# Weight copies ahead of a ScalarE loop, two loads on another queue, and Gram products four units earlier

**Trace summary.** The page is one execution under the profiler, slowest core; times in us unless marked ns, Lnnn a source line. Parts: engine busy times, 40 slices in busy tenths (PEclk is TensorE's granted clock), DMA queues, the critical chain, the costliest instruction groups (busy, mean ns, idle before and its releaser), DMA issues.

```text
span 222.2 us, 4252 instructions; the slowest of 8 cores (216.3 to 222.2 us)
## 1 busy us (share of the span) xinstructions
PE 199.2 (90%) x1574; PEld 134.1 (60%) x1574; DVE 144.4 (65%) x327; ACT 121.9 (55%) x261; POOL 62.6 (28%) x76
## 2 busy tenths in 40 slices
PE   7798949999999898998999999899998999999990
PEld 2563743768544344553487755368767656999870
DVE  3587828666687785888873798976483450257345
ACT  2346254346898789685565655857446488303110
POOL 2066625747666673641000000100000110011003
PEclk9999975579999999999999999999999999999996
DMA  4935973020048155059000000000000001000102
GB/s 103 303 95 156 237 158 112 17 55 3 4 120 248 38 142 143 4 152 182 4 0 3 0 3 3 0 4 1 0 3 1 3 0 50 0 0 4 47 0 94
DMA packets 16088, 13.86 MB, mean 62 GB/s; under 512 B 3666, under 2 KB 14867, under 8 KB 16003
## 3 DMA queue, kind: packets, MB, share of 16 engines
q1 hardware_dynamic: 15588, 12.09, 20.3%
q0 software_dynamic: 480, 1.51, 2.5%
HBM read 6.12 MB, written 1.05 MB: 32 GB/s over the span
## 4 chain that ended last, share of the span: by engine, by line
PE 64%; DVE 15%; DMA 7%; ACT 5%; issue 5%; POOL 1%; SPq 1%; DVEq 0%; ACTq 0%
PE work L1058 27%; PE ps_o L1058 13%; PE ps_m L1058 11%; PE ps_s L1058 11%; DVE mx L798 7%; DMA x<-decT 4%; DMA oT<-wkT 3%; ACT pr L569 3%; PE work L1176 1%; DVE x L875 1%; DVE xraw L926 1%; POOL rstd L523 1%; DVE bn L860 1%; ACT turning L562 1%; PE work L1217 1%
## 5 line engine op out<-in xcount | busy, mean ns | idle before, releaser
L798 DVE TENSOR_REDUCE mx<-ps_m 128x1 f32<-128x512 f32 x128 | 85.8, 686 | 38.3 <-PE ps_m L1058 36.9
L569 ACT ACTIVATE pr<-ps_s 128x512 f32<-128x512 f32 x128 | 74.8, 599 | 42.0 <-PE ps_s L1058 40.7
L1058 PE MATMUL ps_m<-ks,qs 96*128 96x512 bf16 x128 | 52.7, 413 | 4.3 <-DVE mx L798 2.5
L1058 PE MATMUL ps_s<-qs,ks 98*128 98x256 bf16 x256 | 49.9, 278 | 3.7 <-ACT pr L569 3.3
L523 POOL TENSOR_TENSOR rstd<-ve,mhalf 128x1 f32<-128x1 f32 x16 | 8.5, 548 | 112.5 <-DVE ve L870 112.5
L1058 PE MATMUL work<-xt,wqkv 128*128 128x512 f32 (+1 forms) x60 | 28.8, 552 | 4.7 <-ACT vs L562 2.9
L1058 PEld LDWEIGHTS ps_s<-qs,ks 98*128 98x128 bf16 x256 | 17.9, 99 | 24.2 <-ACT pr L569 11.7
L1058 PE MATMUL ps_o<-pr,vs 128*17 128x256 f32 x512 | 30.7, 380 | 0.0
L1058 PEld LDWEIGHTS ps_o<-pr,vs 128*17 128x17 f32 x512 | 13.4, 97 | 14.1 <-issue 4.5
L1058 PEld LDWEIGHTS ps_m<-ks,qs 96*128 96x128 bf16 x128 | 12.9, 101 | 14.1 <-DVE mx L798 9.4
L1058 PEld LDWEIGHTS work<-xt,wqkv 128*128 128x128 f32 x60 | 14.2, 254 | 8.3 <-ACT vs L562 3.1
(11 more groups left out here) (134 smaller groups left out, 249.7 us busy)
## 6 DMA issues: line engine op xcount, KB each, us to landing
ks<-parts SPq DMA_DIRECT2D x22, 128.0 KB, 2.4
qs<-parts SPq DMA_DIRECT2D x12, 128.0 KB, 2.3
qs<-parts SPq DMA_DIRECT2D x21, 64.0 KB, 2.0
xraw<-xT SPq DMA_DIRECT2D x4, 256.0 KB, 6.0
x<-x SPq DMA_DIRECT2D x1, 1024.0 KB, 5.7
out<-x SPq DMA_DIRECT2D x4, 256.0 KB, 2.2
turning<-wup SPq DMA_DIRECT2D x1, 520.0 KB
x<-encT POOLq DMA_DIRECT2D x1, 512.0 KB, 7.2
```

What stands on the lines that cost most here:

```text
L569: nc.scalar.activation(pr[:, i % PR_RING, k % 2, 2 * (k // 2):2 * (k // 2) + 2, :], ps_s[:, k % 2, :, :], ACT.Exp, scale=float(HD) ** -0.5 ...
L798: nc.vector.tensor_reduce(mx[:, h // HC, k % 2, h % HC:h % HC + 1], ps_m[:, k % 2, :], AX_X, ALU.max).then_inc(mx_st, 1)
L1058: return nc.tensor.matmul(dst, lhsT, rhs, start=first, stop=last, skip_group_check=True)
```

**Timings so far.**

| | before |
|---|---|
| time of the profiled execution | 224.05 us |
| span of the slowest core (5) | 222.2 us |
| spans of the cores 0 to 7 | 218.2, 217.4, 219.2, 218.6, 219.2, 222.2, 219.6, 216.3 us |
| mean granted TensorE clock, cores 5 and 7 | 0.952, 0.981 |
| busy: TensorE, VectorE, ScalarE, GpSimd | 199.2, 144.4, 121.9, 62.6 us |
| one maximum on VectorE (128x512) | 0.686 us, 128 of them |
| one exponential on ScalarE (128x512) | 0.599 us, 128 of them |
| the chain that ended last | TensorE 64%, VectorE 15%, DMA 7%, ScalarE 5% |

**Task.**

```python
x = layernorm(x + attention(x))     # x (16, 512, 256); 16 heads of 16, rotary positions
x = layernorm(x + ffn(x))
# attention: q, k, v = x @ w.T; rope(q), rope(k); softmax(q k^T / 4) v; @ w_o.T
# ffn:
base = x @ W_base + b_base
h = relu(x @ W_enc[n] + b_enc[n])            # 8 experts n, 256 -> 64
recon = h @ W_dec[n] + b_dec[n]              # 64 -> 256
adp = connected_idx[argmin_n(mean((recon - x) ** 2))]   # one expert for each sequence
out = base + relu(x @ W_down[adp] + b_down[adp]) @ W_up[adp] + b_up[adp]
```

**Modification.** On the sync engine's queue (SP) the loads of the encoder and decoder weights now follow those of the other weights; they were issued by GpSimd after its share of the first stacks. ScalarE copies the high parts of the base, encoder and decoder weights, and the two parts of projection 3, ahead of its loop (they stood at units 0, 4, 5 and 6, 8). In the loop, the stores of projections 4 and 5 begin at units 10 and 12 (15 and 19), their high parts at 17 and 19 (18 and 22), their middle parts at 19 and 21 (20 and 24); the copy of the second sequence's x stands at unit 13 (15). The Gram products of the decoder start at unit 12 (16) and are read at 18 (22). VectorE forms the low part of projection 2 ahead of its loop (it stood in unit 1).

```diff
--- before.py
+++ after.py
@@ -85,9 +85,9 @@
 
 QK_AT = (-4, -3, -2, -1, 3, 6, 22, 34, 42, 53)
 V_AT = ((3, 0), (25, 26))
-GRAM_AT = 16
-
-GRAM_READ, CONSTS_AT = 22, 44
+GRAM_AT = 12
+
+GRAM_READ, CONSTS_AT = 18, 44
 RESIDUAL_AT = 48
 ADAPTERS_AT = 70
 
@@ -102,7 +102,7 @@
 
 
 WEIGHTS_LOW_AT = (24, 41, 27)
-ROPE_AT, WEIGHTS_AT, X_AT = (3, 15, 19), (0, 4, 5), 15
+ROPE_AT, X_AT = (10, 12), 13
 
 STACK_AT = (22, 33, 39, 50, 58, 67)
 
@@ -445,6 +445,8 @@
             sp.dma_start(idn[:, :], ident).then_inc(idn_in, 16)
             load_raw(sp, 1, woT)
             load_raw(sp, 2, W_base)
+            load_raw(sp, 3, encT)
+            load_raw(sp, 4, decT)
             for m in DVE_ROPE:
                 stack(sp, m, [t for t in ROWS if t not in POOL_ROWS.get(m, ())], stack_in)
 
@@ -534,8 +536,6 @@
                 low(w[:, LO, :, tok(1)], whole[:, :, tok(1)], w[:, HI, :, tok(1)], wqklo_st)
             for m, rows in POOL_ROWS.items():
                 stack(pool, m, rows, pool_stack_in)
-            load_raw(pool, 3, encT)
-            load_raw(pool, 4, decT)
             add_identity()
             pool.wait_ge(trig_in, 16 * 2)
             rotate(POOL_ROPE[0])
@@ -696,6 +696,10 @@
             for piece in range(3):
                 store_qk(3, piece)
             middle_part(2)
+            for k in range(2, len(RAW)):
+                high_weight(k)
+            high_part(3)
+            middle_part(3)
             for u in range(END):
                 if 0 <= u // UNITS - LAG < SLOTS:
                     exp(u // UNITS - LAG, u % UNITS)
@@ -711,17 +715,14 @@
                     store_wb()
                 if u == X_AT:
                     high_x(1)
-                for m, at in zip(POOL_ROPE, ROPE_AT):
-                    if m in (4, 5) and u == at:
+                for m, at in zip(POOL_ROPE[1:3], ROPE_AT):
+                    if u == at:
                         for piece in range(3):
                             store_qk(m, piece)
-                    if u == at + 3:
+                    if u == at + 7:
                         high_part(m)
-                    if u == at + 5:
+                    if u == at + 9:
                         middle_part(m)
-                for k, at in enumerate(WEIGHTS_AT):
-                    if u == at:
-                        high_weight(k + 2)
                 for m in POOL_ROPE[3:]:
                     if 0 <= u - QK_AT[m] - QK_READ < 3:
                         store_qk(m, u - QK_AT[m] - QK_READ)
@@ -1004,11 +1005,10 @@
                 dve.wait_ge(whi_st, k + 1)
                 nc.vector.tensor_tensor(w[:, LO], whole, w[:, HI].bitcast(F32),
                                         ALU.subtract).then_inc(wvolo_st, 1)
+            low_part(2)
             for u in range(END):
                 if u < UNITS * SLOTS:
                     maximum(u // UNITS, u % UNITS)
-                if u == 1:
-                    low_part(2)
                 for q in range(QUARTERS):
                     if u == maxima_at(q):
                         negate(q)
```

**Effect.** The edit saved 1.3% of the run time.

The changed kernel takes 221.10 us (median of 4 runs, 220.30 to 221.61) against 224.06 us: ratio 0.987, 95% interval 0.9833 to 0.9908. The spans of cores 0 to 7 in the profiled execution are 217.2, 218.5, 218.5, 217.4, 216.8, 217.1, 216.4 and 217.4 us. Core 5, the slowest before, gained 5.1 us (222.2 to 217.1); core 7, the fastest before, lost 1.1 us. The slowest core sets the time, and it gained 3.7 us.

The account below looks back on a forecast made before the run. Up to about 50 us, waits among TensorE, ScalarE and VectorE's maxima bind; afterwards TensorE is over 90% busy and delays are handed on. A 3.5 us earlier first exponential gives 224.1 less 3.6, 220.5 us, range 217.5 to 224.0.

Parts of the forecast that it names:

- the first wait: TensorE's 2.92 us wait for the copy of the first values shrinks by about 2 us; bank free at 28.6 to 28.9 us.
- GpSimd's rotation of projection 3: Ahead of ScalarE's loop: this, now 1.5 us earlier, and its two parts then hold ScalarE; loop starts near 28 us.
- the chain to the first exponential: Low parts of x at about 34.1 us, last part at 45, first exponential near 45.3 instead of 48.81 us.
- 5 to 6 us for the tenth and later units: Units paced by the maximum of 0.69 us, so the tenth and later ones come this much earlier.
- what the gain was put down to: Early loads and copies ahead of ScalarE's loop shorten TensorE's stall; first exponential gains 3.5 us, slowest core 3 to 4.
- its sum: Slowest core gains 3 to 4 us: 224.1 less 3.6 is 220.5 us.
- both loads run in the gap before the first stacked rows: Encoder and decoder weight loads fit ahead of the first stacked rows; no cost was given for this.
- the clock: May stay up after the shorter stall; perhaps falls during TensorE's wait before the first exponential, costing up to 1 us.
- the prediction's way to a loss: Wait before the first exponential exceeds 3 us on some core, clock falls there, time 225.5 us; chance of slower 0.10.

**Why the prediction came near, and which of its steps failed.**

**The main cause.** Two waits of TensorE stood one behind the other, and two of the edits take them away together. TensorE lost up to 2.92 us at unit 6 to a copy that stood behind the landing of the decoder weights. Ten units later it needed the stacked rows of projection 3, which the sync queue issued late, because it waited for VectorE's low part of projection 2. With the two loads moved to the sync queue and nothing else, the kernel took 223.43 us (ratio 0.9987): unit 7 came 1.1 us earlier, and TensorE stood 1.5 to 3.0 us at unit 16. With VectorE's low part of projection 2 moved ahead of its loop and nothing else, it took 222.93 us (0.9959). With both it took 221.76 us (0.9884, 0.9794 to 0.9975), all of the gain within the uncertainty; the whole change gave 221.10 us (0.987). Added to a kernel that has the early loads and ScalarE's copies ahead of its loop, the low part took the time from 223.33 to 221.28 us, with intervals that do not touch, and the mean of the eight cores' spans from 219.0 to 217.5 us; moved alone it took that mean from 219.2 to 218.9 us only, each with a standard error of 0.1 us. So the two edits help each other by more than the noise.

**Right: the first wait and its size.** The prediction put the first values' bank free at 28.6 to 28.9 us on core 5 and the wait of TensorE about 2 us shorter; it was freed at 28.6 us, and the wait went from 2.92 to 1.14 us. It named GpSimd's rotation of projection 3 as what holds ScalarE next: with those two parts back in ScalarE's loop the first values were copied from 26.1 to 28.8 us on and the wait was gone on all cores. Only the rotation itself began 0.8 us earlier on core 5 (21.96 to 21.18 us) and not 1.5 us.

**Right: the chain to the first exponential.** It put the low parts of x at 34.1 us and the first exponential near 45.3 us on core 5, a gain of 3.5 us, held by the parts of projection 5; measured are 33.94 us and 45.10 us, a gain of 3.71 us. Its 5 to 6 us for the tenth and later units were too much for most of them: on core 5 the tenth came 3.5 us earlier (33.73 to 30.28 us), unit 16 4.0 us and only unit 24 5.9 us (48.57 to 42.63 us). The chain of core 5 in the changed kernel reads (start us, us, what):

```profile
33.94 2.48 POOL xt L488 x2
...
42.71 0.73 POOL turning L516
43.46 0.43 ACT parts L562
43.89 0.07 issue
43.96 0.68 POOL turning L518
44.66 0.42 ACT parts L562
45.08 0.03 issue
45.10 0.61 ACT pr L569
```

**Failed: what the gain was put down to.** The prediction derived the gain from the early loads and ScalarE's copies alone, and no term of its sum was the stack of projection 3 or VectorE's low part. With that low part left where it was and all the rest of the change in place, the kernel took 222.36 us, 1.7 us less than before in the same rounds (224.10 us) where the whole change gave 3.0 us; with the loads and copies alone it took 223.33 us, 0.4 us less (223.76 us in the same rounds). The figure for the first exponential did not need the low part: the median over the cores is 45.0 us without it and 45.2 us with it. What it is worth in the changed kernel lies behind that point: 173.1 us to the end without it, 172.0 us with it (medians).

**Failed: "both loads run in the gap before the first stacked rows".** The gap was not free. The DMA share in 14 to 18 us went from 0.50 and 0.22 to 0.97 and 0.76 on core 5, and TensorE's wait ahead of unit 0, 0.6 to 1.6 us over the eight cores before, is 1.0 to 3.25 us; unit 0 comes 0.6 us later by medians. The Trainium skill ("DMA: Bandwidth & Descriptors", "Issuing engines are not separate DMA queues") says that DMAs started by different engines run on the same 16 DMA engines and interleave; the trace agrees, with the shares and the later unit 0 just given.

**Mis-sized: the clock.** It allowed up to 1 us for a fall ahead of the first exponential. The fall is there, on core 5 from 37.4 to 44.2 us, but TensorE begins unit 24 at 42.63 us all the same, and the first exponential, at 45.10 us, waits for ScalarE and GpSimd. On all eight cores 2.5 to 2.8 us lie between the two, where it was 0.2 us before; the prediction's way to a loss asked for more than 3 us. The first four exponentials then took 3.4 us (45.1 to 48.5) where they had taken 4.9 us before (48.8 to 53.7), with this window of core 5 before, its granted clock 0.66:

```profile
46.00:50.00 4.00, 3.66 (x16) 1.84 (x15) 2.67 (x4) 1.66 (x5) 1.11 (x3) 0.66 0.12 33
```

From the first exponential to the end core 5 needs 172.0 us instead of 173.4. The cores of the two kernels bear out that this is for the most part the clock. Before, it fell once more on seven cores between the first exponential and the last 5 us, or was still low at the exponential, and these needed 173.3 to 173.8 us; core 0, where it did not, needed 172.4 us. In the changed kernel it was back on seven cores no later than 0.3 us behind the first exponential, and they need 171.9 to 172.1 us; on core 1 it was back at 49.3 us, and that core needs 173.8 us. So that term was a gain: 1.4 us on core 5, and 1.6 us by the medians of the eight cores (173.6 to 172.0 us). The new places inside the loop do this and pay for it with a later start: without them the first exponential came at 44.0 instead of 45.2 us, the rest took 173.6 instead of 172.0 us, and the time was 221.28 instead of 221.10 us.

**Mis-sized: one core for eight.** The sum was made on core 5, the slowest in the one execution that was profiled. There it gained 5.1 us and is no longer the slowest; the mean of the eight spans fell from 218.8 to 217.4 us only, and cores 1 and 7 lost 1.1 us each. The first exponentials, 42.6 to 48.8 us before, now lie within 44.5 to 46.5 us. Over many executions the picture is the same, but the cores change parts: of 46 before, core 5 was the slowest in 11 and core 1 in 12. On average, over these 46 and the 4 of the changed kernel, the slowest span fell from 222.0 to 219.2 us and the mean of the eight from 219.2 to 217.8 us, so half of the gain is that the cores have drawn together. That the sum came within 0.6 us of the measured 3.0 us is therefore luck in part: its 3.5 us at the first exponential is that of core 5 in one execution, by medians of the eight cores that point came 0.4 us earlier, and the remainder lay in the rest of the kernel, where the prediction had put a cost.

What was not tried: a stack of projection 3 issued ahead of x and the constants, which would tell how much of the wait at unit 16 is the order of the sync queue. Open is also why the low part gives 0.4% when it is moved alone: the stack of projection 3 is then issued at 30.2 us, no earlier than the 29.7 us before.

**What to carry to other kernels.**

When a wait is removed, look for the next thing that the same engine needs some units later, on every queue that feeds it: here a stack issued in order behind a small VectorE instruction took back all that early loads gave. Try the edits of a bundle apart and in pairs before putting the gain down to one; two that give 0.1% and 0.4% alone gave 1.2% together, and the new places in the loop took 0.7 us off the mean of the eight spans while one of the two was missing, and nothing beside both. Where the slowest of several cores is the metric, make the sum for the fastest core too, since it shows what the next limit is.

**What the runs showed of the hardware.**

An instruction of VectorE was stretched by GpSimd's work. The low part of projection 2 (128x256, two operands in SBUF) took 0.51 to 0.78 us behind the maxima in the kernel before, 1.49 to 1.51 us ahead of them with the loads on the sync queue, and 2.87 to 2.90 us ahead of them with the loads on GpSimd, on all eight cores each time. In the last case it lasted from 21.86 to 24.74 us on core 1, while GpSimd's two multiplications ran from 21.97 to 24.45 us. It had begun 0.11 us before them; in the case of 1.49 us it began 0.36 us after the first and ended 0.3 us after that one. Why it got in between the two there and not in the other case is not shown. The Trainium skill ("SBUF — State Buffer", "Who interferes with whom") says that a VectorE instruction with two SBUF inputs contends with a GpSimd instruction that reads SBUF; the trace agrees, with 2.88 us against some 0.5 us. GpSimd pays too: its second multiplication took 1.44 to 1.48 us with the end of the low part beside it, and 1.26 to 1.30 us in the kernels with the same loads and the low part elsewhere. The first took 1.56 to 1.59 us in all of these, with the low part beside it or not. This is one way in which the two edits help each other: the low part ends at 24.0 us alone, and at 22.8 us once the loads have left GpSimd (medians).
